# Depool of all four batches ahead of the sums, norms and routing, in a fused depool and expert layer

### What is the reference?

```python
# block 1: x = x + xattn(layernorm(x), ctx, lens)
h = rmsnorm(embeds, g_res)
h = jnp.einsum('bld,ed->ble', h, W_in) + b_in
h_patch = rmsnorm(patch_embeds, g_init)[..., :256]
...
_, s = jax.lax.associative_scan(comb, (a_b, u), axis=1)   # decaying sum over the rows
plug = jnp.clip(jnp.cumsum(boundary_mask, axis=1) - 1, 0, plen - 1)
return depool[jnp.arange(bsz)[:, None], plug] + h
# block 2: x = x + ffn(layernorm(x))
logits = jnp.einsum('btd,de->bte', x, gate_w)
probs = jax.nn.softmax(logits, axis=-1)
expert_weights, expert_indices = jax.lax.top_k(probs, 2)
expert_weights = expert_weights / expert_weights.sum(-1, keepdims=True)
for i in range(8):
    wi = jnp.where(expert_indices == i, expert_weights, 0.0).sum(-1)
    h = jax.nn.silu(x @ w1[i]) * (x @ w3[i])
    out = out + (h @ w2[i]) * wi[..., None]
```

### Which lines change?

The order of the calls changes in the programs of five engines; the calls themselves stay. The depool of batches 2 and 3 now stands ahead of the sums of the earlier batches on TensorE and VectorE (on TensorE `first` is parted into `depool` and `turned`). On GpSimd the powers stand between the gathers, the first batch's gathers in two halves around the third batch's power. On ScalarE the two first splits of the expert weights stand together ahead of the last batch's norm. The DMA queue stores and loads in the matching order. The logits go to bank 7 in place of bank 6, which the ranks use; so `logits_of` waits only until the previous logits were copied, and `ranks` waits for the base.

```diff
--- before.py
+++ after.py
@@ -228,7 +228,7 @@
 
         bank = [stack.enter_context(nc.psum_tensor(f"bank{n}", [P, HALF], f32)) for n in range(8)]
         pT, pH, pD = bank[0:2], bank[2:4], bank[4:6]
-        p_logit = bank[6][:, 0:TPB * E]
+        p_logit = bank[7][:, 192:192 + TPB * E]
         p_rank = bank[6][:, 64:64 + TPB * E]
         p_total = bank[6][:, 128:128 + E]
         p_prefix = bank[7][:, 0:4 * B]
@@ -383,27 +383,45 @@
             sp.dma_start(z_dram[T:T + P, :], zeros[:, :]).then_inc(s["z_rows"], 16)
 
 
-            parts = [(0, m) for m in range(3)]
-            for k in range(B + 2):
-                if k >= 2:
-                    b = k - 2
-                    sp.wait_ge(s["x1_ready"], PAIRS * (b + 1))
-                    sp.dma_start(out[b * S:(b + 1) * S, :].rearrange("(j p) d -> p j d", p=P),
-                                 x_all[:, b * TPB:(b + 1) * TPB, :]).then_inc(s["x1_rows"], 16)
-                if k + 2 < B:
-                    sp.wait_ge(s["hp_ready"], TPB * (k + 1))
-                    sp.wait_ge(s["sq_ready"], TPB * (k + 1))
-                    load_ctx(k + 2)
-                if k < B:
-                    sp.wait_ge(s["dep_ready"], PAIRS * (k + 1))
-                    sp.dma_start(depool_dram[k].rearrange("(j p) d -> p j d", p=P), dep)\
-                      .then_inc(dep_rows[k], 16)
-                if k >= 2:
-                    sp.wait_ge(s["z_ready"], TPB * (b + 1))
-                    sp.dma_start(z_dram[b * S:(b + 1) * S, :].rearrange("(j p) d -> p j d", p=P), z[:, b % 2])\
-                      .then_inc(z_out[b], 16)
-                for e, m in parts[max(k - 1, 0):k]:
-                    raw_load(sp, e, e, s["raw_first"], (m,))
+            def next_ctx(b):
+                sp.wait_ge(s["hp_ready"], TPB * (b - 1))
+                sp.wait_ge(s["sq_ready"], TPB * (b - 1))
+                load_ctx(b)
+
+            def dep_out(b):
+                sp.wait_ge(s["dep_ready"], PAIRS * (b + 1))
+                sp.dma_start(depool_dram[b].rearrange("(j p) d -> p j d", p=P), dep).then_inc(dep_rows[b], 16)
+
+            def x1_out(b):
+                sp.wait_ge(s["x1_ready"], PAIRS * (b + 1))
+                sp.dma_start(out[b * S:(b + 1) * S, :].rearrange("(j p) d -> p j d", p=P),
+                             x_all[:, b * TPB:(b + 1) * TPB, :]).then_inc(s["x1_rows"], 16)
+
+            def z_rows_out(b):
+                sp.wait_ge(s["z_ready"], TPB * (b + 1))
+                sp.dma_start(z_dram[b * S:(b + 1) * S, :].rearrange("(j p) d -> p j d", p=P), z[:, b % 2])\
+                  .then_inc(z_out[b], 16)
+
+            def first_weights(m):
+                raw_load(sp, 0, 0, s["raw_first"], (m,))
+
+            next_ctx(2)
+            dep_out(0)
+            next_ctx(3)
+            dep_out(1)
+            dep_out(2)
+            first_weights(0)
+            x1_out(0)
+            dep_out(3)
+            first_weights(1)
+            z_rows_out(0)
+            x1_out(1)
+            first_weights(2)
+            z_rows_out(1)
+            x1_out(2)
+            z_rows_out(2)
+            x1_out(3)
+            z_rows_out(3)
 
 
             sp.wait_ge(s["table_ready"], 1)
@@ -470,13 +488,13 @@
                 pool.wait_ge(s["vin_ready"], 2 * (b + 1))
                 pool.tensor_tensor(rs[:, b % 2], vin[:, :], neg_half[:, :], ALU.pow).then_inc(s["rs_ready"], 1)
 
-            def gather(b):
+            def gather(b, tiles=range(TPB)):
 
                 pool.wait_ge(s["plug_ready"], 1)
                 pool.wait_ge(dep_rows[b], 16)
                 if b >= 2:
                     pool.wait_ge(s["xd_ready"], b - 1)
-                for j in range(TPB):
+                for j in tiles:
                     n = b * TPB + j
                     pool.indirect_dma_start(dg[:, b % 2, j, :], None, depool_dram[b][:, :],
                                             bass.IndirectOffsetOnAxis(ap=plugi[:, n:n + 1], axis=0))\
@@ -487,15 +505,20 @@
                 pool.tensor_tensor(rs2[:, :], vin2[:, :], neg_half[:, 0:TPB], ALU.pow)\
                     .then_inc(s["rs2_ready"], 1)
 
-            for k in range(B + 2):
-                if k < B:
-                    pow1(k)
-                if k == 0:
-                    pad_out()
-                if 1 <= k <= B:
-                    gather(k - 1)
-                if k >= 2:
-                    pow2(k - 2)
+            pow1(0)
+            pad_out()
+            pow1(1)
+            gather(0, range(0, PAIRS))
+            pow1(2)
+            gather(0, range(PAIRS, TPB))
+            pow1(3)
+            gather(1)
+            pow2(0)
+            gather(2)
+            pow2(1)
+            gather(3)
+            pow2(2)
+            pow2(3)
 
 
             raw_load(pool, 1, 1, s["raw_ready"])
@@ -624,29 +647,36 @@
                 act.wait_ge(s["gap_ready"], b + 1)
                 act.activation(egap[:, :], gap[:, :], ACT.Exp).then_inc(s["egap_ready"], 1)
 
+            def first_hi(m):
+                act.wait_ge(s["raw_first"], RAW_SEM)
+                split_hi(act, 0, m)
+
             squares(0)
-            for k in range(B + 3):
-                if k < B:
-                    norm_first(k)
-                if k + 1 < B:
-                    squares(k + 1)
-                if 3 <= k <= B:
-                    exp_gap(k - 3)
-                if 2 <= k < B + 2:
-                    norm_second(k - 2)
-                if k < B:
-                    transposed_first(k)
-                if k == B:
-
-                    act.wait_ge(s["raw_first"], RAW_SEM)
-                    split_hi(act, 0, 0)
-                if 2 <= k < B + 2:
-                    transposed_second(k - 2)
-                if k == B + 1:
-                    exp_gap(k - 3)
-                    split_hi(act, 0, 1)
-                if k == B + 2:
-                    exp_gap(k - 3)
+            norm_first(0)
+            squares(1)
+            transposed_first(0)
+            squares(2)
+            norm_first(1)
+            transposed_first(1)
+            squares(3)
+            norm_first(2)
+            transposed_first(2)
+            norm_first(3)
+            norm_second(0)
+            transposed_second(0)
+            transposed_first(3)
+            norm_second(1)
+            exp_gap(0)
+            transposed_second(1)
+            norm_second(2)
+            exp_gap(1)
+            transposed_second(2)
+            first_hi(0)
+            first_hi(1)
+            norm_second(3)
+            exp_gap(2)
+            transposed_second(3)
+            exp_gap(3)
 
 
             act.wait_ge(s["table_ready"], 1)
@@ -991,8 +1021,8 @@
             position(0)
             norm_first(0)
             position(1)
+            stats_first(1)
             position(2)
-            stats_first(1)
             depooled(0)
             position(3)
             norm_first(1)
@@ -1001,33 +1031,33 @@
             plugs_end()
             stats_first(2)
             depooled(1)
-            for k in range(2, B + 3):
-                if k < B:
-                    norm_first(k)
-                if 4 <= k != B + 1:
-                    places(k - 4)
-                if k < B + 2:
-                    second(k - 2)
-                if k == B + 1:
-                    places(k - 4)
-                    norm_second(k - 2)
-                    place_rows(0)
-                if k == B + 2:
-                    place_rows(1)
-                    place_rows(2)
-                if k >= 3:
-                    route(k - 3)
-                if k <= B:
-                    norm_second(k - 2)
-                if k + 1 < B:
-                    stats_first(k + 1)
-                if k < B:
-                    depooled(k)
-                if k == B:
-
-                    dve.wait_ge(s["hp_ready"], B * TPB)
-                    dve.wait_ge(s["sq_ready"], B * TPB)
-            places(B - 1)
+            norm_first(2)
+            stats_first(3)
+            depooled(2)
+            norm_first(3)
+            second(0)
+            depooled(3)
+            norm_second(0)
+            second(1)
+            norm_second(1)
+            route(0)
+            second(2)
+            places(0)
+            norm_second(2)
+            route(1)
+            second(3)
+
+            dve.wait_ge(s["hp_ready"], B * TPB)
+            dve.wait_ge(s["sq_ready"], B * TPB)
+            place_rows(0)
+            norm_second(3)
+            places(1)
+            route(2)
+            places(2)
+            place_rows(1)
+            place_rows(2)
+            route(3)
+            places(3)
 
 
             count = [0]
@@ -1319,9 +1349,7 @@
                                       src[:, j, k * P:(k + 1) * P], ident[:, :])
                 mm.then_inc(signal, 1)
 
-            def first(b):
-
-
+            def depool(b):
                 if b == 0:
                     pe.wait_ge(s["affine_step"], 6 + len(decay))
                 if b >= 1:
@@ -1333,6 +1361,8 @@
```

(46 more changed lines are left out.)

### What did one profiled run look like?

One profiled execution on the slowest core, in us unless ns is written; L12 is line 12 of the kernel. 1 busy time (PEld: TensorE's weight loads), 2 busy tenths in 40 slices (PEclk: granted clock), 3 DMA queues, 4 the chain that ended last, 5 costly groups with the idle time before them and its releaser, 6 DMA issues.

```text
span 462.6 us, 11846 instructions
## 1 busy us (share of the span) xinstructions
PE 399.6 (86%) x2269; PEld 343.7 (74%) x2270; DVE 314.8 (68%) x835; ACT 193.5 (42%) x334; POOL 204.3 (44%) x215
## 2 busy tenths in 40 slices
PE   0769795526899999999999999999999999899963
PEld 0557784414688888888888888888888888678862
DVE  7986876899766577655775775677577457756540
ACT  2455435202353364334554553544455335543310
POOL 6346543313345266434653662565466323324212
PEclk9979787555989999999999999999999999999977
DMA  6947785701677688757997896789689654536532
GB/s 187 338 171 239 240 256 185 275 2 34 215 243 218 151 244 257 206 150 188 254 247 208 255 262 183 204 226 274 198 246 262 178 148 136 163 103 155 144 91 24
DMA packets 79130, 89.79 MB, mean 194 GB/s; under 512 B 6871, under 2 KB 59351, under 8 KB 79111
## 3 DMA queue, kind: packets, MB, share of 16 engines
q1 hardware_dynamic: 64279, 55.23, 37.2%
q0 software_dynamic: 14832, 34.35, 29.7%
HBM read 58.76 MB, written 30.80 MB: 194 GB/s over the span
## 4 chain that ended last, share of the span: by engine, by line
PE 71%; DVE 7%; issue 4%; DMA 2%; POOL 1%; ACT 1%; DVEq 1%; ACTq 0%; POOLq 0%
PE bank L1439 67%; PE bank L1446 2%; DMA dg<-depool_rows,plugi 1%; DVE ctx_sb L978 1%; DMA out<-yblk,itok 1%; POOL dg L481 1%; ACT split L342 1%; PE bank L1393 1%; PE bank L1372 1%; DVE split L348 1%; DVE split L1229 0%; DVE batch L1066 0%; PE bank L1318 0%; DVE onehot_lo L1062 0%; POOL out L521 0%
## 5 line engine op out<-in xcount | busy, mean ns | idle before, releaser
L1439 PE MATMUL bank<-split,xT_hi 128*128 x592 | 170.9, 411 | 7.2 <-DVE xT_lo L1170 3.4
L1439 PEld LDWEIGHTS bank<-split,xT_hi 128*128 128x128 f32 x592 | 108.1, 192 | 30.9 <-issue 9.4
L1439 PEld LDWEIGHTS bank<-split,hT 128*128 128x128 f32 x888 | 113.3, 194 | 4.9 <-ACT yblk L684 1.0
L1439 PE MATMUL bank<-split,hT 128*128 (+1 forms) x888 | 114.5, 286 | 1.5 <-ACT yblk L684 0.7
L521 POOL DMA_INDIRECT out<-yblk,itok x37 | 77.0, 2080 | 76.1 <-ACT yblk L684 68.7
L677 ACT ACTIVATE gact<-bank 128x512 f32<-128x512 f32 x74 | 44.3, 599 | 145.3 <-PE bank L1439 134.5
L1177 DVE TENSOR_TENSOR hmul<-gact,bank 128x512 f32<-128x512 f32 x74 | 50.9, 687 | 75.2 <-ACT gact L677 74.2
L1439 PE MATMUL bank<-split,xT_lo 128*128 x296 | 94.0, 399 | 0.0
L513 POOL DMA_INDIRECT xblk<-z_rows,gidx x40 | 41.3, 1033 | 87.4 <-DVE gidx L1216 79.1
L348 DVE TENSOR_TENSOR split<-raw,split x22 | 50.4, 2292 | 28.5 <-ACT split L342 28.5
L1439 PEld LDWEIGHTS bank<-split,xT_lo 128*128 128x128 f32 x296 | 56.8, 192 | 13.8
(11 more groups left out here) (196 smaller groups left out, 335.2 us busy)
## 6 DMA issues: line engine op xcount, KB each, us to landing
raw<-in_L_ffn_w POOLq DMA_DIRECT2D x84, 256.0 KB
swap_rows<-swap_in SPq DMA_DIRECT2D x74, 256.0 KB
swap_out<-swap_rows SPq DMA_DIRECT2D x74, 256.0 KB
ctx_sb<-in_ctx SPq DMA_DIRECT2D x4, 1024.0 KB, 6.3
raw<-in_L_ffn_w SPq DMA_DIRECT2D x12, 256.0 KB
x_all<-in_x SPq DMA_DIRECT2D x4, 512.0 KB, 8.5
depool_rows<-gact SPq DMA_DIRECT2D x4, 512.0 KB, 3.1
out<-x_all SPq DMA_DIRECT2D x4, 512.0 KB
```

What stands on the lines that cost most here:

```text
L1439: mm = pe.matmul(out_, xp, w_, start=start and n == 0, stop=stop and n == 2)
```

### What were the times without the change?

| | |
|---|---|
| median of 3 runs | 463.32 us (461.34 to 465.73) |
| the profiled execution | 464.25 us, span 462.6 us |
| its mean granted TensorE clock | 0.926 |
| TensorE matmuls busy | 399.6 us (86%) |
| VectorE busy | 314.8 us (68%) |
| GpSimd busy | 204.3 us (44%) |
| ScalarE busy | 193.5 us (42%) |
| DMA | 89.79 MB, 194 GB/s over the span |

### Did it help?

The kernel now needs 1.3% less time.

The changed kernel takes 457.76 us (median of 5 runs, 457.1 to 460.46) against 463.34 us (median of 5, 461.34 to 465.73) before. The medians stand 5.6 us apart. The ratio is 0.9869, 95% interval 0.9842 to 0.9895: 1.3% faster, by the interval between 4.9 and 7.3 us. The profiled execution is the slowest of the five (460.46 us, span 458.9 us, mean granted clock 0.932); it is read for where things happen in the early stage, and the medians for what the change is worth.

A forecast was written before the change was run, and what follows sets the result against it. Early stages were taken as bound by a chain through GpSimd, gathers, VectorE and TensorE, then by TensorE's expert matmuls. 3.5 us to the variance plus 0.6 us behind it, about 4.1 us, gave 459.2 us, range 455.5 to 463.0.

The forecast's parts named there:

- The expert stage passes it on: Behind the table of experts: the diff leaves TensorE's expert matmuls alone, so the stage passes on about 4.1 us in full.
- 3.5 us up to the write of the last batch's variance: Early stage: last sum at about 68.5 us and variance at 73 us instead of 76.55 us, 3.5 us early.
- The fourth depooled batch: Early stage: with all depools first, this batch should be stored by about 53 us.
- The fourth batch's gathers: On GpSimd, with powers between gathers: estimated at 55 to 60.5 us; before, the first of them started at 63.70 us.
- The last gather: Fourth batch on GpSimd: what moves; landed at 65 us, 7 us early, though not all of that arrives.
- 0.6 us from there to the last ranks: Last variance to last ranks, 15.5 us before: the other PSUM bank's saving, net of a new wait, 0.6 us.
- a wait of the ranks for the fourth batch's transposes: Ahead of the third batch's ranks: gives back about half of VectorE's 1.10 us saved on the logits.
- The rival to the other side: Third batch's squares delay VectorE and the second batch's powers, late weight splits the last norm: 466 us; slower given 0.07.
- The late splits of the first weights: Part of the slower case, on the expert weights' first splits: they hold up the last norm; 466 us in all.

### Why was the prediction right, and where its step was too small?

The forecast was 459.2 us, 4.1 us less than before; the change brought 5.6 us by the medians, and the ratio says faster by 1.3% (95% interval 1.05% to 1.58%). The forecast gave slightly more to a change within 1% than to one over 1%.

**The main cause.** In the early stage VectorE's own queue sets the end. From the second batch's norm to the table of experts it has 28 us of work of its own in both kernels (28.07 and 28.00 us). In the kernel before it also waits 5.59 us there: 1.57 us for a power of GpSimd, 2.48 us for the last gather, 1.10 us for logits and 0.44 us for an exponent. The changed kernel has none of these waits, and the table begins 5.50 us sooner (86.64 us against 92.14 us). The waits go because all depools, and so the gathers, come earlier, the powers stand between the gathers, and the logits, in a bank of their own, no longer wait for the base (the running count of rows of each expert). Four variants bear it out: the new order with the old bank, the old order with the new bank, the new order with the last two batches' gathers ahead of the second powers, and the new order with the early powers behind whole gathers. Their tables begin between 90.37 and 94.51 us, with 27.69 to 28.56 us of own work each, and the rest is waits or a late start. VectorE's lead is thin: in the changed kernel the last gather of the fourth batch landed at about 68.7 us and VectorE asked for it at 68.79 us, so a shorter VectorE queue would meet the gathers there.

**The expert stage passes it on: right.** It was said that TensorE's expert matmuls aren't touched and that the stage only starts sooner. 5.50 us at the table stand beside 5.6 us in the medians. In the profiled executions alone the stage behind the table took 1.8 us more after the change (372.26 us against 370.46 us), and one stretch of matmuls ran 2.62 us slower there; that this is the cause isn't shown, as the stage took 369.35 us in an execution where the same stretch was 1.35 us slower than before.

**3.5 us up to the write of the last batch's variance: right in size, in part by luck.** It measured 3.46 us (76.55 to 73.09 us). The path there was partly off. The fourth depooled batch was to be stored by 53 us; its store was issued at 50.00 us and landed 6.1 us later. The fourth batch's gathers were put at 55 us and started at 58.80 us, because the power of the second batch, which stands ahead of them on GpSimd, waits for a variance of 57.32 us. The last gather was to land at 65 us, 7 us early; it landed at about 68.7 us, 3.3 us early. It did no harm, as VectorE reached the fourth sum at 68.79 us (forecast 68.5) with the rows there, less than 0.1 us after they landed. The 3.5 us of room that the forecast had at this sum weren't there. So the thought that the thing moved is the last gather named a wait that vanished, not what sets the new time: with these gathers started 2.78 us sooner still, ahead of the power, the last variance came 5.30 us later and the kernel took 1.0014 of the time of before.

**0.6 us from there to the last ranks, the places of rows among the experts: the step that was too small.** It measured 2.04 us (15.51 to 13.47 us). The forecast took off VectorE's 1.10 us for the logits and gave half of it back for a wait of the ranks for the fourth batch's transposes. That wait didn't arise: the transposes end at 77.51 us and the picked experts, which the ranks need as well, are there only at 78.40 us; the ranks wait 0.95 us for these and run at 78.46 us. Also gone is VectorE's wait of 0.44 us for the exponent, which the forecast left out; the last 0.50 us of the 2.04 us lie in VectorE's instructions there, which were busy for 13.07 us before and 12.57 us after. The bank alone, in the old order, took 1.50 us off this stretch (15.59 to 14.09 us, both measured to the table).

**The bank was read as a small saving by itself; it is what makes the new order pay.** This is the larger fault, hidden by a total that came out close. The new order with the old bank took 1.0024 of the time of before (0.9995 to 1.0053), the table 2.37 us later. The new bank with the old order took 0.998 (0.9959 to 1.0), the table 1.77 us sooner. Together it is 5.50 us sooner: under the new order the bank is worth 7.87 us. (By the ratios of the times it is 7.2 us; in the trace with the old bank the third sum also began 0.76 us later, for a gather that landed late, which is no doing of the bank.) With the old bank the logits had to wait until VectorE had updated the base for the batch before, and the new order moved that update behind a sum. TensorE then stood 5.14 us at the logits of the second batch, and the fourth batch's product behind them started at 70.15 us in place of 63.41 us, 1.66 us of it because the logits ahead of it ran at a granted clock of 0.50 in place of 1.00. The Trainium skill, page "PSUM — Partial Sum Buffer", section "Engine vs sequencer instructions", states that matmuls start and complete in program order; the trace agrees, as that product, which didn't need the base, ran only after the logits. The same page, in "PSUM bank collisions raise a hardware error", wants accesses of different engines guarded by bank and quadrant, not by address; by that rule the wait could be dropped once the 32 columns of logits were in a bank that VectorE didn't read for the base. No run here tries the collision.

**The rival to the other side** had the third batch's squares hold up VectorE and the powers. In the changed kernel VectorE does wait in that stretch, 2.37, 1.42 and 0.97 us for the depool's matmuls, and never for the squares, but the second batch's `nb` is as early as before (58.64 and 58.48 us), so all is back by then. The late splits of the first weights didn't hold up the last norm either: ScalarE ends them at 73.82 us and then waits 0.87 us for VectorE. What threatened the change was nearer to that than the numbers say: with the early powers put behind whole gathers two thirds of the gain were lost (ratio 0.9954, last variance 4.10 us later).

**What stays open.** Three variants of the changed kernel wrote the last variance later than it did: by 5.68 us with the old bank, by 5.30 us with the last two batches' gathers ahead of the second powers, and by 4.10 us with the early powers behind whole gathers. They were sized at 0, 1 to 2 and 1 to 2 us ahead of the runs. The traces give the chain for each, a late GpSimd or TensorE step, and in the first two a slower clock on top. With the old bank two groups of matmuls took 3.58 + 6.13 us in place of 1.92 + 3.70 us; what part of the loss is the clock's wasn't measured by itself.

### What carries over to other kernels?

Before costing a new order of calls on in-order engines, list for each call what its semaphore waits for and ask where the new order puts the producer: here a wait that cost 1.10 us in the old order would have cost the whole change in the new one, and a change of one PSUM bank removed it. Find the engine that has the most own work up to the join (28 us of VectorE here) and count only its waits; a gather that lands sooner than this engine asks for it is worth nothing, and may cost the short operation that it was put ahead of. When two parts of a change are timed, time each alone too: -1.77 and +2.37 us made -5.50 us together.

### What did the runs show of the hardware?

After one and the same gap TensorE's clock fell in some executions and not in others. Late in the expert stage TensorE waits 3.28 us for a split of weights (L348), in all six traces. In the kernel before the matmuls that follow run at the higher level (granted clock 1.00). In the chain that ended last they are:

```profile
405.84 3.07 PE bank L1439 x12
```

In the profiled execution of the changed kernel the granted clock over the same matmuls is 0.50, the lower level:

```profile
400.30 5.48 PE bank L1477 x12
405.78 0.43 PE bank L1484 x2
```

That is 2.41 + 0.21 us lost, and it may be part of the spread between runs of one kernel (3.4 us here, 4.4 us before). In the other four traces these 12 matmuls took 5.49, 5.48, 4.42 and 4.60 us. The first two are at 0.50 throughout like the changed kernel; in the last two the clock changed on the way. The Trainium skill, page "TensorE: Matmul & The Clock Gate", section "What's actually happening", states two levels, 2.4 and 1.2 GHz, and that at the start of a kernel the point where the level changes varies from run to run; the traces agree on the levels (granted clock 1.00 and 0.50) and show the varying late in a kernel too. At half of the clock these matmuls took 1.79 times as long (5.48 against 3.07 us), not twice. The product with the input weight took 6.13 and 6.24 us at a mean granted clock of 0.60 and 0.59, against 3.70 us at 1.00.

An indirect gather of 128 rows holds GpSimd for 0.95 to 0.99 us (medians of the six traces; single ones up to 2.06 us) with 0.30 us between two, so four of them are 5 us in which no power can run. So the place of the powers among the gathers matters: with the early ones behind whole gathers VectorE had 2.5 us of delay by 45.17 us, and wrote the last variance 4.10 us later.
